# Layer norm of x one batch further ahead, and a new order of TensorE's work in a transformer layer with experts

**Trace summary.** The page is one execution under the profiler, slowest core; times in us unless marked ns, Lnnn a source line. Parts: engine busy times, 40 slices in busy tenths (PEclk is TensorE's granted clock), DMA queues, the critical chain, the costliest instruction groups (busy, mean ns, idle before and its releaser), DMA issues. The chain is left out here.

```text
span 1977.6 us, 29703 instructions
## 1 busy us (share of the span) xinstructions
PE 1754.8 (89%) x8866; PEld 910.9 (46%) x8866; DVE 1312.0 (66%) x3710; ACT 827.7 (42%) x2962; POOL 708.7 (36%) x903
## 2 busy tenths in 40 slices
PE   6889998989898989898989898989899883888686
PEld 3445555555555555555555555555555442322221
DVE  3667686868686868686868686868686745433343
ACT  1445353535353535353535353535354511222121
POOL 2534343434343434343434343434342311132232
PEclk9899999999999999999999999999999896888798
DMA  4000101010101010101010101010104053799883
GB/s 172 22 11 12 45 1 54 0 54 0 54 0 54 0 54 0 54 0 54 0 54 0 54 0 54 0 54 0 44 0 188 12 213 99 253 326 321 277 267 60
DMA packets 36163, 144.40 MB, mean 73 GB/s; under 512 B 3024, under 2 KB 3280, under 8 KB 31824
## 3 DMA queue, kind: packets, MB, share of 16 engines
q1 hardware_dynamic: 28944, 125.96, 16.9%
q0 software_dynamic: 7168, 17.83, 4.3%
HBM read 117.29 MB, written 26.48 MB: 73 GB/s over the span
## 5 line engine op out<-in xcount | busy, mean ns | idle before, releaser
L455 ACT ACTIVATE ex<-psum,low 128x128 f32<-128x128 f32 (+1 forms) x1024 | 416.6, 421 | 459.1 <-DVE low L660 459.1
L401 POOL TENSOR_SCALAR ex<-ex,rden 128x128 f32<-128x128 f32 (+1 forms) x512 | 405.0, 807 | 512.9 <-DVE cmul L669 512.9
L904 PE MATMUL psum<-wqkv_sb,xnT 128*128 128x512 f32 x768 | 353.4, 604 | 0.8 <-issue 0.8
L660 DVE TENSOR_REDUCE low<-psum 128x2 f32<-128x256 f32 (+1 forms) x512 | 259.6, 548 | 77.5 <-PE psum L934 77.5
L904 PE MATMUL psum<-wo_sb,oT 128*128 128x512 f32 x512 | 230.7, 605 | 33.8 <-ACT pexp L495 28.9
L455 ACT ACTIVATION_READ_ACCUMULATOR ex<-psum,low 128x1 f32 x1024 | 211.2, 206 | 0.0
L904 PEld LDWEIGHTS psum<-wqkv_sb,xnT 128*128 128x128 f32 x768 | 139.8, 192 | 153.4 <-issue 153.4
L678 DVE SCALAR_TENSOR_TENSOR diff<-ex,cmul 128x128 f32<-128x128 f32 (+1 forms) x512 | 189.4, 431 | 25.4 <-POOL ex L401 25.2
L380 POOL TENSOR_SCALAR ve<-mv 128x1 f32<-128x1 f32 x96 | 25.6, 267 | 439.3 <-DVE mv L625 439.3
L904 PEld LDWEIGHTS psum<-wo_sb,oT 128*128 128x128 f32 x512 | 96.6, 194 | 146.8 <-issue 141.0
L463 ACT COPY diffT<-psum 128x384 f32<-128x384 f32 x256 | 111.8, 500 | 122.4 <-PE psum L914 122.4
(11 more groups left out here) (159 smaller groups left out, 2581.4 us busy)
## 6 DMA issues: line engine op xcount, KB each, us to landing
w_slot<-wexp SPq DMA_DIRECT2D x32, 2304.0 KB, 10.7
table<-row SPq DMA_DIRECT2D x16, 576.0 KB, 2.8
xt<-x SPq DMA_DIRECT2D x16, 512.0 KB, 3.4
ct<-ctx SPq DMA_DIRECT2D x16, 512.0 KB, 3.5
x<-x SPq DMA_DIRECT2D x16, 512.0 KB, 3.4
out<-x SPq DMA_DIRECT2D x16, 512.0 KB, 2.7
wqkv_sb<-wqkv SPq DMA_DIRECT2D x3, 1024.0 KB, 8.4
wo_sb<-wo SPq DMA_DIRECT2D x1, 2048.0 KB, 14.6
```

Source lines behind the costliest of these rows:

```text
L401: ins = nc.gpsimd.tensor_scalar(ex[:, j % 2, 2 * h, s], ex[:, j % 2, 2 * h, s], rden[:, j % 2, k:k + 1], None, ALU.mult)
L455: ins = nc.scalar.activation(ex[:, j % 2, q, s], psum[:, q, s], ACT.Exp, bias=low[:, j % 2, k:k + 1], scale=-1.0, accum_out=den[:, j % 2, ...
L660: ins = vec.tensor_reduce(low[:, j % 2, at:at + 2], psum[:, 2 * h:2 * h + 2, t * P:P + 2 * t * P], AX.X, ALU.min)
L904: return nc.tensor.matmul(out_, lhsT, rhs, start=start, stop=stop)
```

**Old kernel.**

| | before |
|---|---|
| three runs, median (lowest to highest) | 1983.08 us (1978.04 to 1995.26) |
| profiled execution, its own time | 1979.35 us |
| its span in the profile | 1977.6 us |
| TensorE busy (matmuls) | 1754.8 us, 89% |
| VectorE busy | 1312.0 us, 66% |
| ScalarE busy | 827.7 us, 42% |
| GpSimd busy | 708.7 us, 36% |
| mean granted TensorE clock | 0.959 |
| TensorE busy in one steady round of 99 us (808 to 907 us) | 93.23 us |
| VectorE busy in the same stretch | 74.68 us |
| granted TensorE clock in the same stretch | 1.00 |

**Task.**

```python
x = x + attention(layernorm(x))          # 16 differential heads, 4 key heads, causal; group norm of the heads, then Wo
x = x + cross(layernorm(x), ctx)         # q, k, v from x and ctx over the channels' axis; softmax; weights times v
x = x + experts(layernorm(x))            # router, softmax, the best 8 of 64 experts, silu(h w1) * (h v1), w2

def attention(x):                        # per head
    a1, a2 = softmax(q1 @ k1.T * scale + mask), softmax(q2 @ k2.T * scale + mask)
    out = (a1 - lam * a2) @ v
    out = (out - mean) * rsqrt(var + eps) * gn_w + gn_b    # mean and var of a head over tokens and channels
    return (out * (1 - lambda_init)) @ Wo
```

**Patch.** The statistics and the normalising of x's rows (`normal_rows`) move from the first half of the round before the batch is used to a place ahead of the second half of the output projection's residual, one round earlier; the load of x moves along. The normalising of stage 4's rows moves from the end of a round into the next, behind the read of the group norm's variances. TensorE does the router's products ahead of x's transposes, and in the late units it has the transposes of the cross attention's weights, of the attention's differences and of the queries in another order between its products; ScalarE's and VectorE's lists follow. One of the sorter's eight steps moves ahead by a unit, and seven of eight head statistics are aggregated ahead of the last one's arrival. (TensorE's `unit(s)` becomes `visit(s)`, the scores, and `collect(s - 2)`, the weighing.) The core of it:

```diff
+
+        sp.wait_ge(normed[0], TT)
+        sp.dma_start(xt[:, :, :], rows_of(x, 1)).then_inc(x_in, 16)
...
-            if 1 in rd.stages and more:
-
-                sp.wait_ge(normed[0], TT * (r + 2))
-                alone(sp)
-                sp.dma_start(xt[:, :, :], rows_of(x, r + 2)).then_inc(x_in, 16)
             if 4 in rd.stages:
                 sp.wait_ge(row_in, r - 1)
                 alone(sp)
                 sp.dma_start(rows_of(table, r - 2), row[:, :, :]).then_inc(row_done, 16)
+            if 1 in rd.stages and more:
+
+                sp.wait_ge(normed[0], TT * (r + 3))
+                alone(sp)
+                sp.dma_start(xt[:, :, :], rows_of(x, r + 3)).then_inc(x_in, 16)
...
-                if s1:
+                if rd.key == -1:
                     root(0, r + 1, 0)
                     root(0, r + 1, 1)
                 if s2:
...
                 return
             if s3:
                 root(1, r - 1, 0)
+            if s1 and more:
+                root(0, r + 2, 0)
+                root(0, r + 2, 1)
+            if s3:
                 root(1, r - 1, 1)
...
                 if s3:
                     halves(sums, "vx0", vx[:, 0:2, :])
-                if s1:
-                    halves(turns, "xnT0", xnT[:, 0:2, :])
                 if s4:
                     route(0)
                     route(1)
+                if s1:
+                    halves(turns, "xnT0", xnT[:, 0:2, :])
                 unit(1)
...
                 value(1)
+            if s3:
+                for q in range(2):
+                    halves(turns, f"pT{q}", prT[:, :, q * P:(q + 1) * P])
             if s2:
                 exponentials(UNITS - 1, 1)
-            if s3:
-                for q in range(2):
-                    halves(turns, f"pT{q}", prT[:, :, q * P:(q + 1) * P])
+                turned(UNITS - 2)
+            if s3:
                 halves(sums, "vx1", vx[:, 2:4, :])
-            if s2:
-                turned(UNITS - 2)
             if s3:
                 for q in range(2, 4):
                     halves(turns, f"pT{q}", prT[:, :, q * P:(q + 1) * P])
...
                 halves(turns, "qT0", qT[:, 0:2, :])
             unit(UNITS)
             if s1:
+                exponentials(UNITS, 0)
                 halves(turns, "qT1", qT[:, 2:4, :])
-                exponentials(UNITS, 0)
                 halves(turns, "qT2", qT[:, 4:6, :])
                 halves(turns, "qT3", qT[:, 6:8, :])
...
+            def normal_rows(b):
+
+                dve.wait_ge(x_in, b * 16 + 16)
+                for t in range(TT):
+                    measure(0, t, xt[:, t, :], b)
+                for t in range(TT):
+                    normalise(0, t, xt[:, t, :], xn[:, t, :], b)
 
             def first_half():
 
...
                 if s3:
                     ps, freed = filled(dve, sums, "gvar")
                     vec.tensor_scalar(gve[:, :], ps[:, 0:UNITS], EPS, None, ALU.add).then_inc(freed, 1)
+                if s4:
+                    if not isinstance(r, int) or r > 2:
+                        dve.wait_ge(row_done, (r - 2) * 16)
+                    for t in range(TT):
+                        normalise(1, TT + t, x1[:, t, :], row[:, t, 0:D], r - 2)
                 if s2:
                     lowest(1, 0)
-                if s1:
-                    dve.wait_ge(x_in, (r + 1) * 16 + 16)
-                    for t in range(TT):
-                        measure(0, t, xt[:, t, :])
+                if rd.key == -1:
+                    normal_rows(r + 1)
                 if s2:
                     reciprocals(0)
-                if s1:
-                    for t in range(TT):
-                        normalise(0, t, xt[:, t, :], xn[:, t, :])
                 if s3:
                     dve.wait_ge(groot, r)
                     after(3, vec.tensor_tensor(ga[:, :], grs[:, :], gnw[:, :], ALU.mult))
...
                     ins.then_inc(gdone, 1)
                 if s2:
                     lowest(1, 1)
-                if s1:
-                    halves(turns, "xnT1", xnT[:, 2:4, :])
                 if last:
                     residual(0)
                     residual(1)
                     for t in range(TT):
-                        normalise(1, t, x1[:, t, :], xn2[:, t, :])
+                        normalise(1, t, x1[:, t, :], xn2[:, t, :], r - 1)
                 if s4:
                     for t in range(TT):
                         ps, _ = filled(dve, sums, f"route{t}")
                         after(4, vec.tensor_reduce(rmx[:, t:t + 1], ps[:, 0:EXPERTS], AX.X, ALU.max))
                         vec.tensor_scalar(rnm[:, t:t + 1], rmx[:, t:t + 1], -1.0, None, ALU.mult).then_inc(rmax_in, 1)
+                if s1:
+                    halves(turns, "xnT1", xnT[:, 2:4, :])
                 if s2:
                     difference(0)
                     lowest(2, 0)
...
...
-            early, middle, late, end, rest_of = ([0], [1], [2, 3, 4, 5], [6], [7]) if last else ([0, 1, 2], [3], [4, 5], [6, 7], [])
+            early, fourth, middle, late, end, rest_of = (([0], [], [1], [2, 3, 4, 5], [6], [7]) if last else
+                                                         ([0, 1, 2], [3], [4], [5], [6, 7], []))
+            if s1 and more:
+                normal_rows(r + 2)
             if s3 and not last:
                 residual(1)
             unit(2)
             if s3 and not last:
                 for t in range(TT):
-                    normalise(1, t, x1[:, t, :], xn2[:, t, :])
+                    normalise(1, t, x1[:, t, :], xn2[:, t, :], r - 1)
...
             if s1:
                 rope(3)
+            sort(*fourth)
             lowest_context(0, 1)
...
             sort(*rest_of)
+            if s2:
+                emptied(dve, sums, f"pv{UNITS - 2}")
+                alone(dve)
+                for j in range(UNITS - 1):
+                    vec.bn_aggr(gmv[:, j, :], go6[:, j, :])
             if s1:
                 lowest(UNITS, 0)
...
                 alone(dve)
-                for j in range(UNITS):
-                    ins = vec.bn_aggr(gmv[:, j, :], go6[:, j, :])
-                ins.then_inc(gstat, 1)
+                vec.bn_aggr(gmv[:, UNITS - 1, :], go6[:, UNITS - 1, :]).then_inc(gstat, 1)
                 ps, freed = filled(dve, sums, "gmean")
...
             mixed(1)
-            if s3:
-                if not rd.first(3):
-                    dve.wait_ge(row_done, (r - 1) * 16)
-                for t in range(TT):
-                    normalise(1, TT + t, x1[:, t, :], row[:, t, 0:D])
...
-            unit(1)
-            if s1:
-                pe.wait_ge(normed[0], (r + 2) * TT)
-                turn_chunks("xnT", xn)
+            visit(1)
             if s4:
                 emptied(pe, turns, "rT0")
                 emptied(pe, turns, "rT1")
                 for t in range(TT):
                     product(f"route{t}", [[(rT[:, c, t * P:(t + 1) * P], wr_sb[:, c, :]) for c in range(KC)]], EXPERTS)
+            if s1:
+                pe.wait_ge(normed[0], (r + 2) * TT)
+                turn_chunks("xnT", xn)
             if s3 and not last:
                 pe.wait_ge(gdone, r)
                 output(0)
...
-            unit(2)
+            visit(2)
+            collect(0)
...
-            unit(6)
+            visit(6)
+            collect(4)
             if s1:
                 qkv(1, 2)
             late(6)
 
-            unit(7)
+            visit(7)
             if s3:
                 turn_weights(0)
                 turn_weights(1)
+            collect(5)
+            late(7)
+            if s3:
                 context_v(1)
-            late(7)
-            if s3:
                 turn_weights(2)
                 turn_weights(3)
+
+            collect(6)
             if s1:
 
                 pe.wait_ge(rope_sum, (r + 2) * (3 * TT))
                 turn("kT", [qk[:, t, (UNITS + g) * P:(UNITS + g + 1) * P] for g in range(2) for t in range(TT)])
                 turn_queries(0)
-
-            unit(8)
             if s3:
                 emptied(pe, turns, "pT2")
                 emptied(pe, turns, "pT3")
...
                 mixed(0)
             late(8)
             if s1:
-                turn_queries(1)
                 emptied(pe, turns, "kT")
                 emptied(pe, turns, "qT0")
                 if s2:
                     pe.wait_ge(head_done[0], r * UNITS + UNITS)
                 scores([(0, 0)])
-            if s2:
-                weigh(UNITS - 1)
+                turn_queries(1)
+            collect(7)
             if s1:
                 turn_queries(2)
                 turn_queries(3)
```

More of the change, by code:

```diff
@@ L34 @@
 MASKED = 1e30
-STEPS = [0, 2, 10, 8, 9]
-HALFWAY = [0, 2, 2, 4, 9]
+STEPS = [0, 0, 10, 4, 9]
+HALFWAY = [0, 0, 2, 3, 9]
 SLOTS = 8
@@ L225, in attention @@
     free = {n: sem(f"bank{n}_free") for n in range(4, 8)}
-    stats, ve_in, rooted, normed = ([sem(f"{n}_{m}") for m in ("first", "later")]
```

(60 more changed lines are left out.)

**Estimate beforehand.** TensorE, running in its own order, was taken to bound the steady 98.94 us rounds; 3.7 us won at the head less 0.8 lost at the tail, times about 14 rounds, took 40 us off 1983: 1943 us, range 1920 to 1966.

**After the run.** Change in run time: -1.1%.

The change is faster by 1.1%: 1965.39 us median (1946.24 to 1974.36, 14 runs) against 1985.20 us (1973.81 to 1995.26, 14 runs), ratio 0.9891, 95% interval 0.9865 to 0.9918. The profiled execution of the change took 1965.9 us, its span is 1964.1 us. The mean granted clock of TensorE (the share of its full speed that the chip granted it) fell from 0.959 to 0.949.

A forecast was written before the change was run, and what follows sets the result against it.

The forecast's parts named there:

- The head: Round's head: TensorE's waits of 1.55 us (variances' bank) and 2.21 us (router's bank) go, saving 3.7 us a round.
- the moved norm fits VectorE's 5.72 us pause: Between the output projection's halves: x's norm, with its passes, statistics and a wait for GpSimd, fits VectorE's 5.72 us pause.
- The tail: Round's tail: new waits for unit 6's difference and the second query transposes' copy lose 0.8 us a round.
- The wait for unit 6's difference: Round's tail: difference not ready before about 888.4 us, so its transposes, now ahead of context's value product, wait about 1.2 us.
- The copy of the second query transposes: Round's tail: ScalarE copies only behind four exponentials waiting for VectorE, so the last query transpose waits over a microsecond.
- Net 2.9 us a round: Steady rounds of 98.94 us: the head's 3.7 us won less the tail's 0.8 us lost.
- the 40 us for 14 rounds: Whole kernel: net 2.9 us times about 14 rounds is 40 us off 1983 us.
- That every round would be an undisturbed one: Steady rounds: the same net 2.9 us was counted for each of about 14 rounds, with no term for stretched products.
- That nothing outside the rounds would move: Start and end of the kernel: the sum held only the rounds' gain, with no term for either.
- The strongest way to the other side: Last query transposes' bank delays the mean product and next head by 4 us; about 1987 us; slower given 0.03.

**Why the prediction was right, and which of its terms were off.**

The change was forecast at 1943 us, in a range of 1920 to 1966, and took 1965.39 us: faster, as forecast, by half of the amount. That the range held is luck: the median lies 0.6 us inside its upper end, and five of the 14 runs lie beyond it. The main cause of the gain is the head of the round. Moving x's norm into VectorE's pause between the halves of the output projection, and the other rows' norm behind VectorE's read of the variances, took away two waits of TensorE, 1.55 us for the variances' bank and 2.21 us for the router's bank; the stretch from the variance product to the output projection shrank from 14.62 to 10.47 us, and with the late order (that of TensorE's and ScalarE's work in the last units of a round) put back as before the kernel took 1921.44 us, 3.3% below before, with every steady round at 94.2 us in place of 98.94. The main cause that only 1.1% is left is that late order: it makes two new waits of TensorE, 2.10 us for VectorE's difference and 1.78 us for ScalarE's copy of query transposes, and the granted clock falls behind them in some rounds. By the two ratios to before, 0.989 (0.9865 to 0.9918) and 0.967 (0.9603 to 0.9737), it costs about 44 us, give or take 14; by the profiles 37.1 us of that lie in the rounds, and most of the rest in the expert stage, whose code is the same.

Point by point:

- **The head, put at 3.7 us a round won, as VectorE comes to the scaling of the head outputs some 4 us earlier:** right, and 4.15 us measured. VectorE came to the scaling 4.1 us earlier behind the variance product (4.81 us after it and not 8.95). That the moved norm fits VectorE's 5.72 us pause was right as well: 1.79 us of it were left. It is VectorE's order that counts there, not TensorE's (its two moved norms were not run apart). With the router's products behind x's transposes again, the 2.21 us wait stayed away and a round grew by 0.35 us alone.
- **The tail, put at 0.8 us a round lost to two new waits:** both waits came where they were forecast, but the first of them was mis-sized. The stretch from unit 7's scores to the next round's variance product took 23.81 us before (907.92 - 884.11), and takes 24.94 in an undisturbed round now (806.20 - 781.26), so 1.1 us were lost. The wait for unit 6's difference was put at 1.2 us by the end of VectorE's minimum and 1.4 us for the difference; it is 2.10. VectorE's timeline shows what was left out, in the profile before and in the one after:

```profile
887.42 1.79 DVE L678 SCALAR_TENSOR_TENSOR diff<-ex,cmul 128x128 f32<-128x128 f32 x4 [0.39 <-POOL ex L401]
...
784.51 1.79 DVE L688 SCALAR_TENSOR_TENSOR diff<-ex,cmul 128x128 f32<-128x128 f32 x4 [0.39 <-POOL ex L405]
```

  Between the minimum that stands ahead and the difference VectorE waits 0.39 us for GpSimd's scaling of the maps that the difference reads, and the difference takes 1.79 us and not 1.4. Both are so before the change too: there the difference ended at 889.21 us and not at 888.4, so 0.8 of the missing 0.9 us stood in the trace that the forecast was read from. The copy of the second query transposes comes behind four exponentials, as forecast. ScalarE's timeline:

```profile
798.41 0.37 ACT L463 ACTIVATE ex<-psum,low 128x128 f32<-128x128 f32 x1 [2.02 <-DVE low L670]
...
800.00 1.08 ACT L481 COPY qT<-psum 128x512 f32<-128x512 f32 x2
```

  The first exponential starts at 798.41 us, the copies at 800.00, and TensorE's last query transposes at 800.66, 1.78 us late.
- **Net 2.9 us a round:** 3.0 to 3.1 measured in undisturbed rounds (98.94 less 95.86 to 95.92). This step was right, though by two errors that offset each other (0.4 us too little won in the head, 0.3 too little lost in the tail), and the 40 us for 14 rounds with it: without stretched rounds 44 us would have been won in the rounds.
- **That every round would be an undisturbed one:** this is the step of the sum that failed. It reckoned a new wait at its own length. In six of the 13 middle rounds the products behind the waits were stretched as well, 15.0 us in all: behind the 2.10 us wait the granted clock was 0.66 over 980 to 985 us, and a product of 1.89 us took 3.07. With both waits filled, by putting the value product and the copy back to their places, all middle rounds took 93.5 us, none was stretched, and the time was 1909.71 us. With ScalarE's copy alone put back, TensorE's order stayed, and the 1.78 us wait went together with the stretched products behind it; so there the wait is the cause. For the 2.10 us wait, wait and order are not told apart.
- **That nothing outside the rounds would move:** the sum had no term for the start, and it lost 11.4 us. The norm of batch 1 now stands in the very first round, ahead of the first rotation of the queries, and waits there for a load. VectorE's timeline, then TensorE's:

```profile
23.97 0.69 DVE L631 BATCH_NORM_STATS2 st<-xt 128x6 f32<-128x512 f32 x1 [10.31 <-DMA xt<-x]
...
27.49 0.42 DVE L659 TENSOR_TENSOR rope<-psum,tab 128x256 f32<-128x256 f32 x1
```

```profile
13.70 8.98 PE L924 MATMUL psum<-wqkv_sb,xnT 128*128 128x512 f32 x16 [0.83 <-issue]
28.98 16.74 PE L924 MATMUL psum<-wqkv_sb,xnT 128*128 128x512 f32 x32 [6.30 <-DVE rope L661]
```

  VectorE waits 10.31 us for batch 1's rows and comes to the first rotation at 27.49 us; TensorE, with both product banks full, waits 6.30 us for it, and its products behind that wait run longer. With that one norm moved behind the last rotation, 8.0 us of the start's loss were gone. The other 3.3 us hold the first products, which still ran 1.5 us longer than before, and waits for ScalarE's copies of query transposes.
- **The end** was 4.2 us later in the profiled pair, but the expert stage, whose code is the same, took 301 to 318 us in the eight profiles of this case (303 before, 309 after), so nothing is put down to the change.

The strongest way to the other side was a tail that holds up the next head by 4 us and so loses more than the head wins. It did not come: an undisturbed tail lost 1.1 us. Only the three rounds with products stretched behind both waits took 99.2 us, more than the 98.94 of before, and there the clock did it.

**What to carry to other kernels.**

Price a reordering in an in-order engine by the chain that each moved instruction waits for, through every engine on that chain, and look at what used to fill that time: here one 1.89 us product, moved behind the work that waits, no longer filled the wait, and was itself slowed by the clock that fell behind it. A change that moves work a stage ahead in a pipeline also moves it in the round that fills the pipeline, where its load may just have been asked for. And where TensorE has waits of about 2 us among short instructions, a round's length read off one round is not its mean: list the lengths of all rounds.

**What the runs showed of the hardware that was not expected.**

TensorE's granted clock fell behind waits of 1.78 to 2.35 us, in some rounds and not in others with the same waits: in the change's profile it was 1.00 over 880 to 885 us and 0.66 over 980 to 985 us. With ScalarE's order alone put back a stretched product took up to 3.57 us against 1.89, close to twice. The Trainium skill, page "TensorE: Matmul & The Clock Gate", section "What's actually happening", has the clock at one of two levels, 1.2 or 2.4 GHz, never between them; by that the 0.66 is a mean over a stretch that holds both, and the product of nearly twice its length agrees. Before each of these falls in the rounds TensorE had run short transposes, scores and weighings and then waited. At the start the granted clock was 0.83 over 29.0 to 45.7 us, behind a wait of 6.30 us that long products had preceded. In the kernel before, a wait of 2.21 us ahead of the output projection brought no fall (granted clock 1.00 from 808 to 907 us); no run here tells apart whether that is due to what came ahead of the wait, and no run tells why the falls skip some rounds. They do follow a pattern: in the kernel that differs from the change in the first round alone the same six middle rounds were stretched, and with the value product alone put back the round lengths repeat every four rounds (96.9, 95.2, 95.2 and 98.3 us). Among the 14 runs of the change, the fastest (1946.24 us) has a mean granted clock of 0.956 and the slowest (1974.36 us) 0.945.

The load of batch 1's rows was issued at 10.70 us and landed 13.2 us later, where a load of this size lands after 3.2 us at the median; in between the same queue moved the weights issued ahead of it, at some 400 GB/s. The Trainium skill, page "DMA: Bandwidth & Descriptors", section "Queues, rings and completion order", says that each DMA engine takes the descriptors of a queue in order; the late landing agrees with that.
